# A graph message-passing kernel: the shift packed into the destination word, the self part kept in the record table's space, and eleven turns without a test

## The chip, the core and the metric

The kernel runs on one core of a Trainium2 chip. The metric is device time in microseconds, the median of several runs. The core has five engines with a queue each: PE (matmul), DVE (vector), ACT (scalar), POOL (here almost only indirect DMAs) and SP (DMAs and their waits). An engine executes its own queue in order; the queues meet at semaphores alone.

## What is computed

Inputs: 6,250 nodes with 128 features, and 200,000 edges sorted by destination, each with a source, four harmonics and a distance. Distances run to 48 and the cutoff is 6, so about one edge in eight gives a message.

```
h = relu(layernorm(x))
sc  = linear(h, sc_ws, sc_wv)         # self part
l1  = linear(h, lin1_ws, lin1_wv)     # gathered by source
weight = MLP(radial basis(distance))  # 8 -> 64 -> 64 -> 128, per edge
msg = products of l1[src], the 4 harmonics and weight   # 256 per edge
agg = segment_sum(msg, dst) / max(count, 1)
out = x + sc + alpha * linear(agg, lin2);  alpha = tanh(agg_s @ alpha_w)
```

The count of a node is over all its edges, those past the cutoff too.

## The kernel before

**Front.** `list_rows` on DVE picks the edges that matter (those within the cutoff, and one per destination that has none) in two parts. Each part has 125 rows of edges. Part 0 (776 per row) gives a list of edge numbers, by which POOL fetches eight-word records from a table in HBM (`first_records`, 96 indirect DMAs, twelve groups of eight). Part 1 (824 per row) is compacted on the chip. Its rows hold seven words per edge, four in `pay4` and three in `pay3` (distance, source with count, destination plus 1). An array `shift` says how far left each edge must go, and the network of ten steps (loop over `k`, L816 to L826) moves an edge by 2^k where bit k of its shift is set. A step computes the bit (L818), the bit times the shift (L819), the mask `took` in PSUM (L821), copies both payloads under the mask (L822, L823) and takes the shift along (L824). Between two steps, `between` runs other DVE work: the layernorm factors (`norm`) that ACT waits for in `lin1_out`, `add_self`, and the radial part (`radial`, `basis`, `windows`) of the first two groups of edges.

**Node part, beside the network.** PE, ACT and DVE normalise the nodes and multiply them by both linear layers. ACT copies each block's 256 columns out of PSUM into `lss`, a ring of two batches (L595). Its first half goes to the table `l1_tab` in HBM, its second half is added to `base` on DVE by `add_self` (L758, 13 instructions). ACT waits for that addition before it writes a ring place again.

**Placement.** After the network DVE zeroes what does not belong (L828, L833, L835). PE then places the 7 words by matmuls with one-hot tiles (`place_b`, L1230, 56 matmuls), DVE reads PSUM and unpacks (`placed_out`, L854 to L865), and SP stores the records. Meanwhile ACT clears `big`, which had held the tables and lists and becomes the accumulator `agg` (L627, L671). `messages` of group 0 writes to space that the payload occupied, so it must follow the placement.

**Edge loop.** Groups of 1,024 edges; this input has 25. A half is one group: `messages` (L975 to L994), `windows` and one-hot of the next group, four additions of PE's sums into `agg` (L1003, first of them here called A0), `radial` and `basis` of the group after next, whose source numbers (L926) start POOL's eight gathers (L472). A turn is two halves. `edge_loop` runs 11 turns here as a binary sum: a test for 16 and more (not taken, so a jump over three copies of the body), then 8 turns, a jump over the copy of 4, then 2 and 1. Three groups follow the turns. ACT, PE, POOL and SP have the same structure in their own queues.

**Jumps.** `each_chunk` tests, on PE and DVE, whether a second chunk has to be placed. It has not, so each jumps over six copies of the chunk's code. On PE a copy is 56 matmuls.

## Time and profile before

| | |
|---|---|
| median of 3 runs | 660.74 us (655.75 to 662.18) |
| the profiled execution, its own time | 658.81 us |
| its span in the trace | 657.1 us |
| mean granted PE clock | 0.815 of full speed |
| busy: PE, DVE, ACT, POOL | 417.3, 474.3, 210.9, 320.0 us |
| DMA | 34.38 MB |

The span falls into three stretches: the front up to the loop (0 to about 242 us), 25 groups (to about 620), and the last projection with the output (to 657). No engine is busy all the time; the last chain passes through all of them.

### The profile page before, as it was taken

Reading aid. Unit: us, or ns where it says so; the run is one execution under the profiler, and the core shown is the slowest. Engines: PE = TensorE matmul, PEld = TensorE weight load, DVE = VectorE, ACT = ScalarE, POOL = GpSimd, SP = SyncE. Lnnn points to the kernel's source line nnn. Section 1 sums busy time; section 2 is a strip of 40 time slices with the busy share of each in tenths; the row PEclk is TensorE's granted clock in tenths of the full one; section 3 lists DMA queues with packets and bytes.
Section 4 is the critical chain, followed back from the end, with each engine's and each line's share of the span. In section 5 each row is a group of like instructions: output and inputs, shape, how many; then the busy total and the mean of one; then the engine's idle time right before and its main releaser. Section 6 shows DMA issues by size and latency. Waiting matters only on the chain.

```text
span 657.1 us, 8525 instructions
## 1 busy us (share of the span) xinstructions
PE 417.3 (64%) x2183; PEld 329.4 (50%) x2183; DVE 474.3 (72%) x1095; ACT 210.9 (32%) x478; POOL 320.0 (49%) x336
## 2 busy tenths in 40 slices
PE   0523858570058927778677677777758677776495
PEld 0312645450036926556566555655547565554495
DVE  7988799999995147776777766667666786776345
ACT  3411434435114123333333333333333333333000
POOL 4006777777748006464645645465544454644000
PEclk9956576865556959797988897989797997979688
DMA  9970212221110011111111111111111111111024
GB/s 202 365 172 3 43 36 42 40 54 37 25 28 10 5 37 41 30 46 30 45 31 35 44 30 42 26 42 30 38 38 36 36 36 32 40 32 32 2 60 139
DMA packets 38936, 34.38 MB, mean 52 GB/s; under 512 B 15517, under 2 KB 34563, under 8 KB 38513
## 3 DMA queue, kind: packets, MB, share of 16 engines
q0 software_dynamic: 9472, 13.52, 9.2%
q1 hardware_dynamic: 22396, 13.96, 8.9%
q10 hardware_dynamic: 7020, 6.35, 3.0%
q8 instruction: 20, 0.33, 0.2%
q14 instruction: 28, 0.23, 0.1%
HBM read 23.32 MB, written 10.43 MB: 51 GB/s over the span
## 4 chain that ended last, share of the span: by engine, by line
DVE 31%; PE 26%; issue 16%; POOL 10%; ACT 7%; DMA 5%; DVEq 4%; POOLq 0%; ACTq 0%
POOL hT L472 9%; PE ps L1310 7%; DMA hT<-l_tab,src_g 5%; DVE work L823 5%; PE ps L1328 4%; PE ps L1304 4%; ACT work L636 3%; PE ps L1403 3%; DVEq L1125 3%; PE ps L1230 3%; PE ps L1301 2%; DVE work L822 2%; DVE big L819 2%; DVE big L824 2%; DVE ps L821 2%
## 5 line engine op out<-in xcount | busy, mean ns | idle before, releaser
L472 POOL DMA_INDIRECT hT<-l_tab,src_g x200 | 206.9, 1035 | 206.9 <-DVE src_g L926 151.3
L1328 PE MATMUL ps<-work 128*128 128x144 f32 x800 | 131.9, 311 | 53.0 <-DVE big L1003 25.2
L1328 PEld LDWEIGHTS ps<-work 128*128 128x128 f32 x800 | 111.8, 203 | 62.3 <-DVE big L1003 33.6
L477 POOL DMA_INDIRECT rec_st<-rec_tab,ids x96 | 105.5, 1099 | 72.8 <-DVE ids L876 43.8
L636 ACT ACTIVATE work<-hT,recw 128x128 f32<-128x128 f32 x200 | 61.1, 388 | 143.7 <-DMA hT<-l_tab,src_g 122.0
L1003 DVE TENSOR_TENSOR big<-big,ps 128x432 f32 x100 | 60.5, 605 | 49.5 <-PE ps L1331 37.3
L1310 PE MATMUL ps<-w,work 128*128 128x256 f32 x200 | 71.8, 522 | 17.2 <-ACT work L662 17.2
L1310 PEld LDWEIGHTS ps<-w,work 128*128 128x128 f32 x200 | 49.7, 261 | 54.2 <-ACT work L662 45.5
L1266 PE MATMUL ps<-wl,hT 128*128 128x256 f32 x98 | 36.6, 519 | 32.9 <-ACT lss L595 32.9
L1304 PE MATMUL ps<-work,w 128*128 128x512 f32 x50 | 37.4, 839 | 17.2 <-ACT work L660 17.2
L822 DVE COPY_PREDICATED work<-ps,work 125x4092 f32<-125x4092 int32 (+9 forms) x10 | 43.0, 4302 | 0.3
L1266 PEld LDWEIGHTS ps<-wl,hT 128*128 128x128 f32 x98 | 21.6, 250 | 42.6 <-ACT lss L595 40.6
L975 DVE TENSOR_TENSOR work<-hT,recw 128x768 f32<-128x768 f32 x25 | 24.0, 958 | 26.0 <-issue 25.1
L595 ACT ACTIVATE lss<-ps,a_norm 128x256 f32<-128x256 f32 x49 | 22.2, 476 | 48.3 <-DVE base L758 23.7
L1301 PE MATMUL ps<-rbfT,w 64*128 64x128 f32 x200 | 31.9, 305 | 9.0 <-ACT rbfT L656 9.0
L1298 PE MATMUL ps<-ident,rbf 128*64 128x128 f32 x25 | 7.0, 282 | 43.3 <-DVE rbf L950 43.3
L1301 PEld LDWEIGHTS ps<-rbfT,w 64*128 64x128 f32 x200 | 26.6, 204 | 14.4 <-ACT rbfT L656 14.4
L998 DVE TENSOR_TENSOR work<-iota,dloc 128x1152 f32<-128x1152 f32 x25 | 33.8, 1351 | 0.0
L823 DVE COPY_PREDICATED work<-ps,work 125x3069 f32<-125x3069 int32 (+9 forms) x10 | 32.4, 3244 | 0.0
L1331 PE MATMUL ps<-work,cnt 128*128 128x144 bf16 x200 | 29.7, 231 | 0.0
L666 ACT ACTIVATE work<-work 128x1152 bf16<-128x1152 f32 x25 | 28.8, 1151 | 0.9 <-DVEq L1152 0.9
L662 ACT ACTIVATE work<-ps 128x512 f32<-128x512 f32 x25 | 14.9, 597 | 39.6 <-PE ps L1304 39.6
(194 smaller groups left out, 669.3 us busy)
## 6 DMA issues: line engine op xcount, KB each, us to landing
hT<-l_tab,src_g POOLq DMA_INDIRECT x200, 2.6
base<-in_x SPq DMA_DIRECT2D x4, 768.0 KB, 13.5
l_tab<-lss ACTq DMA_DIRECT2D x12, 256.0 KB, 2.3
rec_tab<-big ACTq DMA_DIRECT2D x1, 2716.0 KB
out_x<-base SPq DMA_DIRECT2D x6, 448.0 KB
rec_st<-rec_tab,ids POOLq DMA_INDIRECT x96, 2.4
work<-in_edge_attr SPq DMA_DIRECT2D x1, 1442.0 KB
big<-in_edge_attr SPq DMA_DIRECT2D x1, 1358.0 KB
```

Source lines behind the costliest of these rows:

```text
L472: po.indirect_dma_start(gath[:, s, t, :], None, l1_tab, bass.IndirectOffsetOnAxis(src_g[:, s, t:t + 1], 0)).then_inc(s_gat[s], 16)
L477: po.indirect_dma_start(rec_st[:, g, REC * t:REC * t + REC], None, rec_tab, bass.IndirectOffsetOnAxis(ids[:, G * g + t:G * g + t + 1], 0)) ...
L636: ins = nc.scalar.activation(gsh0[:, t, :], gath[:, s, t, :], ACT.Copy, scale=recw[:, s, t, SH:SH + 1])
L822: did(v.copy_predicated(pay4[:, 0:w - far, :], took[:, 0:w - far].unsqueeze(2).broadcast_to([ROWS, w - far, W4]), pay4[:, far:w, :]))
L823: did(v.copy_predicated(pay3[:, :, 0:w - far], took[:, 0:w - far].unsqueeze(1).broadcast_to([ROWS, W3, w - far]), pay3[:, :, far:w]))
L998: return v.tensor_tensor(hot[:, s, :, :], iota[:, :].unsqueeze(1).broadcast_to([P, G, WIN]), dloc[:, s, :].unsqueeze(2).broadcast_to([P, G ...
L1003: return v.tensor_tensor(part, part, ps_s[q % 2], ALU.add)
L1266: mm(ps_ls[b % 2], node, wl[:, :], start=True, stop=True).then_inc(s_lp, 1)
L1301: last = mm(ps_z[:, P * j:P * (j + 1)], w1[:, j, :], rbfT[:, :], start=True, stop=True)
L1304: mm(ps_z, w2[:, :], h1[:, :], start=True, stop=True).then_inc(s_z2, 1)
L1310: last = mm(ps_w[s][:, 2 * j:2 * j + 2, :], h2[:, P * j:P * (j + 1)], w3[:, :, :], start=True, stop=True)
L1328: mm(ps_s[q % 2][:, c, :], msg[:, 2 * q + t, P * c:P * (c + 1)], hot[:, s, 2 * q + t, :], start=(t == 0), stop=(t == 1))
```

## The change

1. *Network.* The shift goes into bits 13 and up of the destination word, `dst_shift`, the third word of `pay3`. One instruction packs it ahead of the steps (waited for through `s_lists`). A step is then a mask (bit 13 + k of the moved word, written to PSUM) and the two copies. After the network one instruction keeps the valid words (`kept`), and the payload is cleared in seven instructions, one per word, each with its own count on `s_pay`; PE waits for each word.
2. *Self part.* `lin1_to` lets ACT write both halves into `big`, where the record table was: the ring for `l1_tab`, and a place of its own for each self block. `add_self` goes out of the network; two additions (3,072 and 3,200 columns) follow the payload. ACT first waits (`s_rtab`) until the record table is written to HBM.
3. *Order.* `radial(0)` moves from step 5 to 4, `basis(0)`, `radial(1)` and `windows(0)` to step 6, the one-hot to 7, `basis(1)` to 8. `messages` of a group moves to the end of the half before; that of group 0 stands ahead of `placed_out`. `gsh0`, `dot` and `msg` have space outside the payload.
4. *ACT.* It clears `big` in five pieces after the first radial chains, and reads the placed words out of PSUM (`placed_read`), in DVE's place. PE waits for `s_placed`, which ACT now raises.
5. *Turns.* Part 1 has at least 12 groups by a maximum (`MIN_B`), so `FIXED` = 11 turns run without a test. All binary copies stand behind one test, `loops_n > fixed`.

Cut to its core:

```diff
+MIN_B = 12
+FIXED = (LEAD + MIN_B - 2) // 2
-        def edge_loop(engine, name, loops_n, turn, step):
+        def edge_loop(engine, name, loops_n, turn, step, fixed=FIXED):
+            with engine.Fori(0, fixed) as k:
+                turn(k)
             done = engine.alloc_register(name)
-            engine.reg_mov(done, 0)
+            engine.reg_mov(done, fixed)
...
-            with engine.If(loops_n >= MANY):
+            with engine.If(loops_n > fixed):
                 for length in TURNS:
-                    if length >= MANY:
-                        some(length)
+                    some(length)
             engine.sem_inc(step, 1)
-            for length in TURNS:
-                if length < MANY:
-                    some(length)
...
-                    act.wait_ge(s_base, B - 1)
...
-                    nc.scalar.activation(lss[:, B % 2, b % XB, :], ps_ls[b % 2], ACT.Copy, scale=a_norm[:, b:b + 1]).then_inc(s_lsb, 1)
+                    nc.scalar.activation(lin1_to(b), ps_ls[b % 2].rearrange("p (k c) -> p k c", k=2), ACT.Copy, scale=a_norm[:, b:b + 1]).then_inc(s_lsb, 1)
...
+            late_weights()
+            act.wait_ge(s_lists, 1)
+            nc.scalar.memzero(big[:, SELF_END:place_at]).then_inc(s_zero, 1)
+            nc.scalar.memzero(big[:, place_end:FC * AGGW]).then_inc(s_zero, 1)
             hot_copy(0, 0)
-            act.wait_ge(s_placed, 1)
             times_first(0, 0, 0)
+            act.wait_ge(s_pay, 1)
+            nc.scalar.memzero(big[:, place_at:place_end]).then_inc(s_zero, 1)
...
+            for k in range(2):
+                act.wait_ge(s_base, k + 1)
+                nc.scalar.memzero(big[:, 0:SELF_HALF] if k == 0 else big[:, SELF_HALF:SELF_END]).then_inc(s_zero, 1)
...
+            placed_read(0)
+            each_chunk(act, groups_b, lambda c: GB * c, CHB, placed_read)
+            act.sem_inc(s_placed, 1)
...
-                    link(v.tensor_scalar(bit[:, far:w], shift[:, far:w], k, 1, ALU.logical_shift_right, ALU.bitwise_and))
-                    link(v.tensor_tensor(move[:, far:w], bit[:, far:w], shift[:, far:w], ALU.mult))
                     if q == 1:
-                        link(v.tensor_tensor(took[:, 0:w - far], move[:, far:w], shift[:, 0:w - far], ALU.is_ge))
+                        link(v.tensor_scalar(took[:, 0:w - far], dst_shift[:, far:w], 13 + k, 1, ALU.logical_shift_right, ALU.bitwise_and))
                         did(v.copy_predicated(pay4[:, 0:w - far, :], took[:, 0:w - far].unsqueeze(2).broadcast_to([ROWS, w - far, W4]), pay4[:, far:w, :]))
-                        did(v.copy_predicated(pay3[:, :, 0:w - far], took[:, 0:w - far].unsqueeze(1).broadcast_to([ROWS, W3, w - far]), pay3[:, :, far:w]))
-                    link(v.tensor_tensor(shift[:, 0:w - far], shift[:, 0:w - far], move[:, far:w], ALU.max))
+                        link(v.copy_predicated(pay3[:, :, 0:w - far], took[:, 0:w - far].unsqueeze(1).broadcast_to([ROWS, W3, w - far]), pay3[:, :, far:w]))
...
-                if k <= 5:
-                    add_self(2)
-                if k == 6:
-                    add_self()
...
+            dve.wait_ge(s_lsb, NBLK)
+            for lo, hi in ((0, NBLK // 2), (NBLK // 2, NBLK)):
+                v.tensor_tensor(base[:, lo:hi, :], base[:, lo:hi, :], self_part[:, lo:hi, :], ALU.add).then_inc(s_base, 1)
+            messages(0, 0, 0, own)
             placed_out(0)
...
-            dve.wait_ge(s_zero, 2)
+            dve.wait_ge(s_zero, 5)
...
-                messages(g, s, i, own)
...
+                if following:
+                    messages(g + 1, 1 - s, i + s, own)
...
-                    pe.wait_ge(s_pay, 1 if words == W4 else 2)
                     for f in range(words):
+                        pe.wait_ge(s_pay, f + 1 if words == W4 else W4 + f + 1)
...
             each_chunk(pe, groups_b, lambda c: GB * c, CHB, place_b)
+            pe.wait_ge(s_placed, 1)
```

Three places in the order of the queues. First DVE, the start of the network with its first step; before, `big` is `shift` and its helpers and `work` the payload:

```order
L810 SCALAR_TENSOR_TENSOR big<-big,pad_off 125x824
L818 TENSOR_SCALAR big<-big 125x1023
L819 TENSOR_TENSOR big<-big 125x1023
L821 TENSOR_TENSOR ps<-big 125x1023
L822 COPY_PREDICATED work<-ps,work 125x4092
L823 COPY_PREDICATED work<-ps,work 125x3x1023
L824 TENSOR_TENSOR big<-big 125x1023
L749 RECIPROCAL rstd<-std 128x4
L750 TENSOR_TENSOR a_norm<-a_in,rstd 128x4
L758 TENSOR_TENSOR base<-base,lss 128x512 x2
L818 TENSOR_SCALAR big<-big 125x1022
```

The same place of the changed kernel:

```order
L832 SCALAR_TENSOR_TENSOR big<-big,pad_off 125x824
L837 SCALAR_TENSOR_TENSOR work<-big,work 125x824
L844 TENSOR_SCALAR ps<-work 125x1023
L845 COPY_PREDICATED work<-ps,work 125x4092
L846 COPY_PREDICATED work<-ps,work 125x3x1023
L779 RECIPROCAL rstd<-std 128x4
L780 TENSOR_TENSOR a_norm<-a_in,rstd 128x4
L844 TENSOR_SCALAR ps<-work 125x1022
```

The last row of each is the start of the second step. A step goes from six instructions to three, and the two additions to `base` are gone from between the steps.

Second DVE, from the end of the network. Before:

```order
L828 SCALAR_TENSOR_TENSOR big<-big,end_place 125x1024
L833 SCALAR_TENSOR_TENSOR work<-big,work 125x4096
L835 SCALAR_TENSOR_TENSOR work<-big,work 125x3072
L1105 TENSOR_LOAD plan
L1105 ISA x2
L1106 TENSOR_LOAD plan
L1106 ISA x2
L1107 TENSOR_LOAD plan
L1107 ISA x2
L854 COPY rec_b<-ps 128x128x4
L856 CAST packed<-ps 128x128
L857 TENSOR_SCALAR last_dst<-ps,after_last 128x128
```

After:

```order
L858 SCALAR_TENSOR_TENSOR work<-big,end_place,work 125x1024
L860 SCALAR_TENSOR_TENSOR work<-work 125x1024 x4
L863 SCALAR_TENSOR_TENSOR work<-work 125x1024 x3
L1124 TENSOR_LOAD plan
L1124 ISA x2
L1125 TENSOR_LOAD plan
L1125 ISA x2
L1126 TENSOR_LOAD plan
L1126 ISA x2
L1129 TENSOR_TENSOR base<-base,big 128x3072
L1129 TENSOR_TENSOR base<-base,big 128x3200
L997 TENSOR_TENSOR work<-hT,recw 128x768
```

The two wide clearings are seven narrow ones. The additions to `base` and the first product of `messages` (L997) stand where `placed_out` began; `placed_out` follows them without reading PSUM.

Third ACT, from the last radial activation to the loop. Before, L288 and L281 are the tests of `edge_loop`:

```order
L660 ACTIVATE work<-ps 128x512
L662 ACTIVATE work<-ps 128x512
L671 ACTIVATE big<-big 128x9960
L666 ACTIVATE work<-work 128x1152
L636 ACTIVATE work<-hT,recw 128x128 x8
L288 COMPARE_AND_BRANCH
L281 ISA
L281 COMPARE_AND_BRANCH
```

After, up to the first read of the placed words:

```order
L667 ACTIVATE work<-ps 128x512
L616 ACTIVATE wagg<-wv 64x32 x3
L677 ACTIVATE big<-big 128x2016
L678 ACTIVATE big<-big 128x9448
L671 ACTIVATE work<-work 128x1152
L641 ACTIVATE xT_sq<-hT,recw 128x128 x8
L682 ACTIVATE big<-big 128x512
L687 ACTIVATE big<-big 128x4096
L687 ACTIVATE big<-big 128x3200
L701 TENSOR_LOAD plan
L701 ISA x2
L695 ACTIVATE rec_b<-ps 128x128x4
```

One clearing (and an earlier one of 9,312 columns ahead of the radial chains) is five, the products of group 0 come ahead of the end of the placement, and the reads of PSUM follow the clearings.

## Rows read from the trace of the kernel before

**Rows 1.** The page: the span, and the chain that ended last by engine

```profile
span 657.1 us, 8525 instructions
...
DVE 31%; PE 26%; issue 16%; POOL 10%; ACT 7%; DMA 5%; DVEq 4%; POOLq 0%; ACTq 0%
```

**Rows 2.** Groups by line on DVE, 75.2 to 199: busy us, mean ns, idle before

```profile
L822 DVE COPY_PREDICATED work<-ps,work 125x4092 f32<-125x4092 int32 (+9 forms) x10 | 43.0, 4302 | 0.3
...
L821 DVE TENSOR_TENSOR ps<-big 125x1023 int32<-125x1023 int16 (+9 forms) x10 | 11.3, 1132 | 0.3
L758 DVE TENSOR_TENSOR base<-base,lss 128x512 f32<-128x512 f32 (+1 forms) x13 | 8.1, 663 | 0.2
L819 DVE TENSOR_TENSOR big<-big 125x1023 int16<-125x1023 int16 (+9 forms) x10 | 6.6, 657 | 0.3
L824 DVE TENSOR_TENSOR big<-big 125x1023 int16<-125x1023 int16 (+9 forms) x10 | 6.2, 622 | 0.0
L818 DVE TENSOR_SCALAR big<-big 125x1023 int16<-125x1023 int16 (+9 forms) x10 | 4.4, 435 | 0.1
```

**Rows 3.** Timeline of DVE, the network's ends: start, us, engine, line

```profile
75.29 0.43 DVE L818 TENSOR_SCALAR big<-big 125x1023 int16<-125x1023 int16 x1
...
88.34 0.42 DVE L818 TENSOR_SCALAR big<-big 125x1022 int16<-125x1022 int16 x1
...
197.30 0.17 DVE L968 TENSOR_REDUCE span_i<-ps 128x1 int32<-128x8 f32 x1 [1.06 <-PE ps L1323]
...
198.20 1.28 DVE L828 SCALAR_TENSOR_TENSOR big<-big,end_place 125x1024 int16<-125x1024 int16 x1
```

**Rows 4.** Timeline of PE, radial chain and placement

```profile
198.43 0.39 PE L1298 MATMUL ps<-ident,rbf 128*64 128x128 f32 x1 [1.17 <-DVE rbf L950]
...
208.27 20.36 PE L1230 MATMUL ps<-work 125*128 125x128 f32 x112
```

**Rows 5.** Timeline, from the placement to the loop's first addition

```profile
223.31 0.69 DVE L854 COPY rec_b<-ps 128x512 f32<-128x512 f32 x1 [16.10 <-PE ps L1230]
...
229.93 0.28 DVE L865 CAST rec_b<-unpacked 128x128 f32<-128x128 int32 x1
...
235.51 0.58 PE L1318 MATMUL ps<-recw,first_row 128*128 128x4 f32 x2 [6.89 <-issue]
236.33 0.96 DVE L975 TENSOR_TENSOR work<-hT,recw 128x768 f32<-128x768 f32 x1 [6.12 <-issue]
...
245.05 0.60 DVE L1003 TENSOR_TENSOR big<-big,ps 128x432 f32 x1 [1.98 <-PE ps L1331]
```

**Rows 6.** Windows: busy of PE, PEld, DVE, ACT, POOL; PE clock, DMA

```profile
208.00:229.00 21.00, 20.63 (x114) 20.35 (x112) 1.02 (x3) 8.80 (x2) 4.75 (x6) 0.99 0.04 5
```

**Rows 7.** Timeline, after the eighth turn: DVE and PE

```profile
487.66 0.96 DVE L975 TENSOR_TENSOR work<-hT,recw 128x768 f32<-128x768 f32 x1 [4.34 <-issue]
...
491.83 0.58 PE L1318 MATMUL ps<-recw,first_row 128*128 128x4 f32 x2 [3.22 <-issue]
```

**Rows 8.** Timeline of DVE in the loop: an addition, and a back edge

```profile
319.91 0.60 DVE L1003 TENSOR_TENSOR big<-big,ps 128x432 f32 x1 [1.38 <-issue]
...
388.65 0.96 DVE L975 TENSOR_TENSOR work<-hT,recw 128x768 f32<-128x768 f32 x1 [0.83 <-issue]
```

**Rows 9.** Timeline of ACT, the clearing beside the placement

```profile
207.24 8.51 ACT L671 ACTIVATE big<-big 128x9960 uint32<-128x9960 uint32 x1 [2.60 <-DVE work L835]
```

**Rows 10.** The page's groups: ACT's products, eight to a group of edges

```profile
L636 ACT ACTIVATE work<-hT,recw 128x128 f32<-128x128 f32 x200 | 61.1, 388 | 143.7 <-DMA hT<-l_tab,src_g 122.0
```

**Rows 11.** Timeline of POOL's gathers ahead of the loop and in it

```profile
188.36 1.02 POOL L472 DMA_INDIRECT hT<-l_tab,src_g  x1 [6.95 <-DVE src_g L926]
...
200.60 4.16 POOL L477 DMA_INDIRECT rec_st<-rec_tab,ids  x1 [0.30 <-issue]
...
213.33 0.94 POOL L477 DMA_INDIRECT rec_st<-rec_tab,ids  x1 [0.30 <-issue]
...
246.96 0.94 POOL L472 DMA_INDIRECT hT<-l_tab,src_g  x1 [32.70 <-DVE src_g L926]
```

169 lines of the change are left out of this document (92 added, 77 removed).

## The prediction

> **What bounds the kernel now.** I read the page first [rows 1]. DVE leads the last chain with 31% and PE follows with 26%, so no single engine is the answer and each stretch must be read alone. The groups by line and the timeline of DVE show the front. From 75.29 to 198.20 DVE is in the network almost without a gap. The larger part of that is the two copies under the mask (L822 alone has 43.0 us), which the change leaves as they are. The rest is what the change is about [rows 2, 3]. Then the end of the network meets PE: the clearing starts at 198.20, but PE begins the placement only at 208.27, because its queue holds the radial chain of group 1, which waited for `basis(1)` in the last step [rows 4]. The placement lasts 20.4 us, to 228.6. DVE sees the first four words done at 223.31 and is through with unpacking at 230.2. Its loop work then starts at 236.33, after 6.12 us in which it waits for nothing, and PE starts at 235.51 after 6.89 us of the same. The first sum reaches `agg` at 245.05 (A0) [rows 5]. From there on 25 groups follow at about 15 us each, through a ring of gathers, ACT and PE which the change does not touch. So the question is how much earlier A0 of group 0 comes, and whether the loop keeps its pace.
>
> **Network.** Busy time that goes: L818 4.4, L819 6.6, L821 11.3, L824 6.2 and L758 8.1, 36.6 us [rows 2]. Each mask of the new form is one instruction over the same columns, also written to PSUM as 32-bit words. The trace has no instruction just like it. Between the bounds of L818 (16-bit in SBUF, 435 ns) and L821 (written to PSUM, 1,132 ns) I take L821, since it shares the destination. That adds 11.3 us, with 4.4 as the lower bound. The upper bound is the clearing-type row L828, 1,280 ns or 12.8 us [rows 3]. The second copy is now waited for before the next instruction. L824 overlapped its end by about 0.15 us per step, so I add 1.9 for ten steps with their gaps. Packing the shift is one instruction on 824 columns, 1.0 us by L828's 1.28 for 1,024. In the last step DVE idled 1.06 us for PE (L968) [rows 3]; with `windows` two steps earlier that wait is covered. Sum: −36.6 + 11.3 + 1.9 + 1.0 − 1.1 = −23.5. The starts of the rows in the timeline give a little more than busy time does (a first step lasts 75.29 to 88.34 [rows 3]), and I use −24. The network ends near 174.2 instead of 198.2. ACT cannot hold it up: `norm` needs deviations that ACT has ready after one round, and the wait of ACT for the additions to `base` is gone.
>
> The Trainium skill has a rule on the mask: in "VectorE: DVE Perf Modes", under "Why PSUM operands drop a tier", an operand in PSUM takes two of the fast modes away, and 32-bit data then goes at one element a cycle. L821 fits that. By L818's rate instead the network would be 6.9 us shorter.
>
> **Start of the placement.** It needs the first cleared word and a free PE. The word: 174.2 + 1.28 (`kept`) + 1.28 (L828 twice [rows 3]) = 176.8. PE: from the first matmul of the radial chain to the placement behind it was 198.43 to 208.27, 9.8 us, and the basis was written 0.2 us before, so 10.1 [rows 4]. `basis(1)` now ends one step earlier. A first step of 13.05 us [rows 3] becomes one of about 10, and the last has half its columns, so 5.0. PE is free at 174.2 − 5.0 + 10.1 = 179.3 and is still the later one. From the end of the network to the placement: 10.1 before, 5.1 after, −5.0. The words arrive every 1.28 us and PE needs about 3.7 us for each of the first four (15 us by 223.31), so the seven narrow clearings are never waited for. The placement runs from 179.3 to 199.7. Its clock was 0.99 on average [rows 6], right behind the radial chain, and that chain still leads into it.
>
> **From the placement to A0.** Before: 228.6 to 245.05, 16.4 us [rows 4, 5]. Three things go. The unpacking and its reads: ACT reads PSUM in about 1 us, and PE needs only that. `messages(0)` is done before. And one of two far jumps: PE idled 6.89 us over a jump past six chunks and one past three loop bodies; a single far jump in the loop (after the eighth turn) left 4.34 us on DVE and 3.22 on PE [rows 7]. I take 3.5 for the one that stays. PE can start its loop at 203.2, and ACT's word that all is read comes between 201 and 204. First addresses on PE, then `windows`, the one-hot and four register loads on DVE lie ahead of A0. The loads alone left 1.38 us [rows 8], all of it about 4. So A0 is at 207.3, 7.6 us after the placement. −8.8.
>
> The Trainium skill says in "Runtime: NRT & Kernel Launch", "Instruction fetch mechanics", that a taken branch to a target outside the window of fetched pages must wait for a DMA of that page. The 4.34 us behind the far jump [rows 7] against 0.83 at a back edge [rows 8] agree.
>
> **What must be hidden.** *DVE*: eight narrow instructions end at 184.4, the two additions (8.1 us, by L758 [rows 2]) at 192.5, `messages(0)` about 5 us later, 197.5, 2 us ahead of the placement's end. *ACT*: free when PE starts the last matmuls of the chain, about 175.6; 11,464 columns at 8.51 us per 9,960 [rows 9] are 9.8 us, a copy and eight products of 0.388 [rows 10] some 4 more, to 190; then 7,808 columns, 6.7 us, gated by the second addition at 192.5. It ends at 197 to 198. If ACT or DVE slips by more than 2 us, A0 slips with it. *POOL*: this is the closest. Its gathers for group 1 waited until 188.36 for the source numbers; now they come before it is free, and it goes 6.65 us sooner [rows 11]. Its records ended at 214.3, slowed by calls of up to 4.16 us. So it is done at 207.6, or near 202 (sixteen calls of 0.94 + 0.30 from 181.7) if those slow calls do not recur, plus about 1.4 us of register loads. The gathers of group 2 started 1.9 us after A0 (246.96); with A0 at 207.3 they are wanted at 209.2 and POOL is ready at 209.0 at the latest. It does not bind, but it caps what more DVE could save at about 1 us, unless its calls run faster.
>
> **Loop.** The sequence of DVE within a turn stays; only the back edge moves, from ahead of `messages` to behind it. In its new place DVE waits for PE in every other half anyway, so 0. The far jump after turn 8 goes, and one of the same kind comes after turn 11: 0, with −3.5 to +1 for the range. SP's store and loads come earlier by the same shift.
>
> **Sum.** −24.0 − 5.0 − 8.8 = −37.8. The profiled execution would go from 658.81 to 621.0. The median of the runs is 1.9 us above it, so 660.74 − 37.8 = 622.9.
>
> **Rivals.**
> (a) *Forecast*, 617 to 628: 0.62.
> (b) *Less, because a hidden piece shows.* POOL's slow calls [rows 11] came while DVE ran its widest clearings; eight narrow ones, two long additions and `messages(0)` now lie beside POOL. With four more slow calls of 3 us, gathers of group 2 start 8 to 10 us late and the gain is 28 to 30: 631 to 633. ACT's chain of clearings behind the two additions can do the same on a smaller scale. For it: slack is 0 to 2 us everywhere. Against: the calls beside the network's long copies were mostly of the normal length. 0.17.
> (c) *More.* The mask at L818's rate (−6.9), POOL without slow calls (cap at 43), and the jump after turn 11 partly covered (−3.5): 612 to 617. 0.13.
> (d) *Slower.* The turn's body begins at another address, and its back edge comes to cost what a far jump costs. The back edge left 0.83 us on DVE [rows 8], the far jump 4.34 [rows 7]. Eleven times 4.3 are 47 us, against 37.8 of gain: 670. It decides from 3.5 us per turn on. Against it: body and loop form are the same size as in the eight turns that ran without a stall. 0.04. (The Trainium skill, "Runtime: NRT & Kernel Launch", "Instruction fetch mechanics", gives the window as two pages; a body that straddled it would stall so.)
> (e) *It does not do what it says.* If the count of groups asked for more than 11 turns, the binary copies would run as well. The trace shows 25 groups (200 products [rows 10]), which is exactly 11 turns and three halves, so this can only come from the front: gain under 20, 640 to 655. 0.04.
>
> **How the numbers follow.** Range: (a), (b) and most of (c) are 612 to 634, somewhat over 8 in 10, with the scatter of the runs (655.75 to 662.18) inside. A change of under 1% is about what a measurement of this kernel cannot tell from none; that is 654 to 667. Faster by over 1%: (a) to (c) and most of (e), 0.94. Within 1%: 0.02. Slower: (d), 0.04.
>
> **What would show it.** Mask rows near 1.13 us each, and a network of 97 to 99 us instead of 122.9. The placement starting some 5 us after the network's end, released by PE's own chain; at full clock. A0 at 207 ± 4, with DVE's and PE's idle before it at one jump's length. POOL's gathers of group 2 within 2 us of the source numbers, or the calls before them ending after 208 if (b) is right. Starts of `messages` 15.0 to 15.5 us apart and one long pause, after the eleventh turn. I am wrong at the root if that pause appears in every turn, or if the network's copies (L822, L823) themselves become slower.

## The result, and the profile of the changed kernel

| | before | changed |
|---|---|---|
| median of the runs, us | 660.0 (655.75 to 662.18) | 626.0 (620.83 to 629.95) |
| ratio | | 0.9488, 95% interval 0.9403 to 0.9573 |
| profiled execution, us | 658.81 | 620.83 |
| its span, us | 657.1 | 619.1 |

The kernel before ran once more beside the changed one, so its median here is of four runs. The changed kernel, measured once more beside later experiments, had a median of 624.4. By the medians the gain is 34 us the first time and 37 the second, where 37.8 were forecast. The page of the changed kernel: its span, and the chain that ended last by engine and by line.

```profile
span 619.1 us, 8384 instructions
...
POOL 27%; PE 23%; DVE 16%; issue 16%; ACT 7%; DMA 5%; DVEq 4%; POOLq 0%; ACTq 0%
POOL rec_st L484 14%; POOL hT L479 13%; PE ps L1334 7%; DMA hT<-l_tab,src_g 5%; PE ps L1352 5%; ACT xT_sq L641 4%; PE ps L1328 3%; PE ps L1428 3%; DVEq L1146 3%; PE ps L1325 2%; DVE big L1025 2%; ACT work L667 1%; ACT work L665 1%; DVE big L851 1%; DVE big L850 1%
```

POOL had 10% of that chain [rows 1] and now has 27%. That points at an engine which the forecast held to be just off the path, but it is a hint and no more: in the second measurement of the same kernel, with the same slow call, POOL has 11%. There the chain passes through PE's placement where it passes here through POOL's slow call. The groups by line on DVE, 75 to 199 us (busy us, mean ns, idle before), answer to [rows 2]:

```profile
L845 DVE COPY_PREDICATED work<-ps,work 125x4092 f32<-125x4092 int32 (+9 forms) x10 | 43.0, 4304 | 0.3
L846 DVE COPY_PREDICATED work<-ps,work 125x3069 f32<-125x3069 int32 (+9 forms) x10 | 32.4, 3239 | 0.0
L844 DVE TENSOR_SCALAR ps<-work 125x1023 int32<-125x1023 int32 (+9 forms) x10 | 11.2, 1118 | 0.2
L860 DVE SCALAR_TENSOR_TENSOR work<-work 125x1024 f32<-125x1024 f32 x4 | 8.0, 2100 | 0.0
L1129 DVE TENSOR_TENSOR base<-base,big 128x3072 f32<-128x3072 f32 (+1 forms) x2 | 6.8, 3471 | 0.0
L863 DVE SCALAR_TENSOR_TENSOR work<-work 125x1024 f32<-125x1024 f32 x3 | 3.5, 1271 | 0.0
```

The four instructions of a step beside the copies are gone, the masks cost 1,118 ns each, and the copies are what they were. The timeline of DVE, from the end of the network to `messages` of group 2 (start, us, engine, line; `L997` is the first instruction of `messages`, `L1025` an addition into `agg`), answers to [rows 3, 5]:

```profile
173.78 1.28 DVE L858 SCALAR_TENSOR_TENSOR work<-big,end_place,work 125x1024 f32<-125x1024 int16 x1
175.10 8.01 DVE L860 SCALAR_TENSOR_TENSOR work<-work 125x1024 f32<-125x1024 f32 x4
182.96 3.54 DVE L863 SCALAR_TENSOR_TENSOR work<-work 125x1024 f32<-125x1024 f32 x3
186.36 6.81 DVE L1129 TENSOR_TENSOR base<-base,big 128x3072 f32<-128x3072 f32 x2
193.03 1.00 DVE L997 TENSOR_TENSOR work<-hT,recw 128x768 f32<-128x768 f32 x1
...
205.73 0.60 DVE L1025 TENSOR_TENSOR big<-big,ps 128x432 f32 x1 [1.37 <-PE ps L1355]
...
211.20 0.96 DVE L997 TENSOR_TENSOR work<-hT,recw 128x768 f32<-128x768 f32 x1 [0.76 <-issue]
...
230.10 0.17 DVE L963 TENSOR_TENSOR cut<-cosv 128x8 f32<-128x8 f32 x1 [8.42 <-ACT cosv L657]
...
232.98 0.96 DVE L997 TENSOR_TENSOR work<-hT,recw 128x768 f32<-128x768 f32 x1 [0.73 <-issue]
```

A0 is at 205.73, 39.3 us earlier than before. `messages` of group 1 starts at 211.20, that of group 2 at 232.98: 21.8 us for one group, with 8.42 us in which DVE waits for ACT. In the kernel before, group 2 started at 265.80, so only 32.8 of the 39.3 us are left there (trace of the kernel before):

```profile
265.80 0.96 DVE L975 TENSOR_TENSOR work<-hT,recw 128x768 f32<-128x768 f32 x1 [0.87 <-issue]
```

PE in the changed kernel, same stretch (answers to [rows 4]), then the first of ACT's products for group 2:

```profile
178.93 20.36 PE L1254 MATMUL ps<-work 125*128 125x128 f32 x112
201.08 0.38 PE L1342 MATMUL ps<-recw,first_row 128*128 128x4 f32 x2 [1.79 <-ACTq L704]
...
213.67 1.99 PE L1334 MATMUL ps<-w,work 128*128 128x256 f32 x8 [0.69 <-ACT work L667]
...
231.08 0.40 PE L1322 MATMUL ps<-ident,rbf 128*64 128x128 f32 x1 [7.98 <-DVE rbf L972]
...
237.36 3.78 PE L1334 MATMUL ps<-w,work 128*128 128x256 f32 x8 [0.69 <-ACT work L667]
```

```profile
227.28 2.44 ACT L641 ACTIVATE xT_sq<-hT,recw 128x128 f32<-128x128 f32 x8 [13.67 <-DMA hT<-l_tab,src_g]
```

ACT waited 13.67 us for the gathers of group 2. The sines of group 3 stand behind these products in ACT's queue, so `basis(3)` on DVE and the radial chain on PE waited with them. The last two PE rows show one more thing: PE's granted clock was 1.00 from 205 to 225 us and 0.50 (the level of 1.2 GHz) from 225 to 240, so that the eight matmuls that took 1.99 us one group earlier took 3.78. This followed PE's 7.98 us of idle, but it can't be put down to POOL: in three of the runs below where POOL is on time (no last records, no self additions, earlier basis) PE waits at most 1.2 us at a time there, and the same eight matmuls take 3.78 us too. The timeline of POOL tells why the gathers were late (`L484` fetches records, `L479` gathers for a group; group 1's begin at 176.19, group 2's at 214.53):

```profile
165.36 0.94 POOL L484 DMA_INDIRECT rec_st<-rec_tab,ids  x1 [0.30 <-issue]
...
174.10 1.78 POOL L484 DMA_INDIRECT rec_st<-rec_tab,ids  x1 [0.30 <-issue]
176.19 18.67 POOL L479 DMA_INDIRECT hT<-l_tab,src_g  x1 [0.30 <-issue]
195.16 0.94 POOL L479 DMA_INDIRECT hT<-l_tab,src_g  x1 [0.30 <-issue]
...
214.53 0.95 POOL L479 DMA_INDIRECT hT<-l_tab,src_g  x1 [0.30 <-issue]
```

One call of POOL, normally 0.94 us, took 18.67. It lies beside DVE's run of seven clearings, two self additions and the first product of `messages(0)` (L997), which have two inputs in SBUF each and follow each other without a gap. It ends at 194.86, 0.83 us after L997 ends (194.03); the next instruction, L999, has its second input in PSUM. ACT's long clearing lies beside the call as well:

```profile
193.90 0.47 DVE L999 TENSOR_TENSOR work<-hT,ps 128x256 f32<-128x256 f32 x1
...
177.93 8.07 ACT L678 ACTIVATE big<-big 128x9448 uint32<-128x9448 uint32 x1
```

The slow calls before were of 4.16 us [rows 11] and 2.96. In that trace they lie beside the two wide clearings, one call to each, and end 0.8 us after them (204.76 after 203.94, 208.02 after 207.21):

```profile
199.51 4.43 DVE L833 SCALAR_TENSOR_TENSOR work<-big,work 125x4096 f32<-125x4096 int16 x1
203.86 3.35 DVE L835 SCALAR_TENSOR_TENSOR work<-big,work 125x3072 f32<-125x3072 int16 x1
205.06 2.96 POOL L477 DMA_INDIRECT rec_st<-rec_tab,ids  x1 [0.31 <-issue]
```

### The profile page after: what moved, and what is told of

The parts are those of the page before. It is cut to its first block, busy times and chain, and to the rows that moved or that the text cites. A ratio compares the mean times of both kernels' runs of the same rounds, so it can differ in the third digit from the quotient of the medians.

```text
span 619.1 us, 8384 instructions
## 1 busy us (share of the span) xinstructions
PE 414.4 (67%) x2183; PEld 326.3 (53%) x2183; DVE 461.7 (75%) x1057; ACT 211.3 (34%) x484; POOL 326.0 (53%) x336
## 4 chain that ended last, share of the span: by engine, by line
POOL 27%; PE 23%; DVE 16%; issue 16%; ACT 7%; DMA 5%; DVEq 4%; POOLq 0%; ACTq 0%
POOL rec_st L484 14%; POOL hT L479 13%; PE ps L1334 7%; DMA hT<-l_tab,src_g 5%; PE ps L1352 5%; ACT xT_sq L641 4%; PE ps L1328 3%; PE ps L1428 3%; DVEq L1146 3%; PE ps L1325 2%; DVE big L1025 2%; ACT work L667 1%; ACT work L665 1%; DVE big L851 1%; DVE big L850 1%
## 5 line engine op out<-in xcount | busy, mean ns | idle before, releaser
L479 POOL DMA_INDIRECT hT<-l_tab,src_g x200 | 223.3, 1117 | 162.0 <-DVE src_g L948 105.8
L1352 PE MATMUL ps<-work,msg 128*128 128x144 f32 x800 | 130.6, 309 | 47.9 <-DVE big L1025 26.8
L1352 PEld LDWEIGHTS ps<-work,msg 128*128 128x128 f32 x800 | 110.4, 201 | 57.7 <-DVE big L1025 35.5
L484 POOL DMA_INDIRECT rec_st<-rec_tab,ids x96 | 95.1, 991 | 72.8 <-DVE ids L898 43.8
L641 ACT ACTIVATE xT_sq<-hT,recw 128x128 f32<-128x128 f32 x200 | 61.1, 388 | 135.2 <-DMA hT<-l_tab,src_g 134.9
L1025 DVE TENSOR_TENSOR big<-big,ps 128x432 f32 x100 | 60.5, 605 | 46.8 <-PE ps L1355 31.7
L1328 PE MATMUL ps<-work,w 128*128 128x512 f32 x50 | 37.7, 846 | 17.2 <-ACT work L665 17.2
L1290 PE MATMUL ps<-wl,hT 128*128 128x256 f32 x98 | 32.8, 466 | 24.1 <-ACT big L601 23.8
L1290 PEld LDWEIGHTS ps<-wl,hT 128*128 128x128 f32 x98 | 19.2, 221 | 32.7 <-ACT big L601 30.7
L1325 PEld LDWEIGHTS ps<-rbfT,w 64*128 64x128 f32 x200 | 26.5, 204 | 14.4 <-ACT rbfT L661 14.4
L601 ACT ACTIVATE big<-ps,a_norm 128x256 f32<-128x256 f32 x49 | 21.7, 477 | 35.7 <-DVE a_norm L780 26.3
L997 DVE TENSOR_TENSOR work<-hT,recw 128x768 f32<-128x768 f32 x25 | 24.0, 960 | 12.4 <-issue 11.8
```

Source lines behind the costliest of these rows:

```text
L479: po.indirect_dma_start(gath[:, s, t, :], None, l1_tab, bass.IndirectOffsetOnAxis(src_g[:, s, t:t + 1], 0)).then_inc(s_gat[s], 16)
L484: po.indirect_dma_start(rec_st[:, g, REC * t:REC * t + REC], None, rec_tab, bass.IndirectOffsetOnAxis(ids[:, G * g + t:G * g + t + 1], 0)) ...
L641: ins = nc.scalar.activation(gsh0[:, t, :], gath[:, s, t, :], ACT.Copy, scale=recw[:, s, t, SH:SH + 1])
L1025: return v.tensor_tensor(part, part, ps_s[q % 2], ALU.add)
L1290: mm(ps_ls[b % 2], node, wl[:, :], start=True, stop=True).then_inc(s_lp, 1)
L1325: last = mm(ps_z[:, P * j:P * (j + 1)], w1[:, j, :], rbfT[:, :], start=True, stop=True)
```

## Experiments: is it POOL, and what holds its call

**Theory 1**: DVE's instructions with two inputs in SBUF hold POOL's call off, POOL is late by about 7 us, and `messages` of group 2 is what waits. **Rivals**: the call is held by something else (ACT's clearing of 8.07 us, which runs from 177.93 to 186.0, or the DMA queue); or POOL's lateness costs nothing, because PE and the additions into `agg` bound the entry.

Only three of the edited kernels below ran beside the changed kernel itself. The others ran on other chips and are compared with its 626.0 and 624.4; the intervals of their ratios partly overlap with its own, so there the starts in the traces weigh more than the times.

*Move POOL's work out of the way.*

```diff
             sources(0, 0)
-            first_records(LEAD - 2)
             sources(1, 1)
-            first_records(LEAD - 1)
...
+            late = [(g, t) for g in (LEAD - 2, LEAD - 1) for t in range(G)]
+            for g in range(2, 2 + 2 * EASED):
+                sources(g, g % 2)
+                for g1, t in [late.pop(0) for _ in range(min(3, len(late)))]:
+                    one_record(g1, t)
...
```

SP's stores of these two lists move behind its third turn.

> Edit of the changed kernel: POOL's sixteen record gathers of groups 10 and 11, which stand around its gathers of group 1, move behind its gathers of groups 2 to 7, three at a time; SP stores these two lists after its third turn. Nothing else moves. Theory 1 (DVE's long instructions with two inputs in SBUF hold POOL's calls off, and the lateness of POOL is what messages(2) waits for): the gathers of group 1 fall at 165 to 176, before the held stretch, all near 1.25 us each; the gathers of group 2 start with the source numbers, near 207, instead of 214.5; messages(2) starts near 225 instead of 233; PE is not idle for 8 us and its clock does not drop, which is worth up to 2 us more; time 616 to 619 against 626 of the changed kernel. Rival (PE and the additions into agg bound the entry, POOL's lateness costs nothing): POOL early as said, time 625 to 627. Rival (the records in the turns now delay the gathers of groups 3 to 7, since 8 + 3 calls are 13.7 us of an interval of 15): 620 to 626, with DVE waiting on gathers in the first three turns.

Measured: 619.05 us (617.88 to 620.4), ratio 0.940 (0.9351 to 0.945). A0 came at 206.69, no earlier than in the changed kernel, but `messages(2)` at 226.59. POOL waits for the source numbers, 32.68 us, as it did before the change. The timeline of POOL in this run (`L484` is here the gather):

```profile
174.06 1.78 POOL L484 DMA_INDIRECT hT<-l_tab,src_g  x1 [0.30 <-issue]
208.52 0.94 POOL L484 DMA_INDIRECT hT<-l_tab,src_g  x1 [32.68 <-DVE src_g L959]
```

*Leave out eight of POOL's calls.* The output is then not the right one: group 10's edges count twice and group 11's not at all.

```diff
+                of = min(g, LEAD - 2)
...
             sources(1, 1)
-            first_records(LEAD - 1)
```

> Edit of the changed kernel: POOL leaves out the eight record gathers of group 11, and SP stores group 10's records as those of group 11 (group 11's edges are left out, group 10's count twice; the output differs by that). It takes 10 us off POOL's queue between group 1's and group 2's gathers and changes nothing on DVE, ACT or PE. Theory 1: gathers of group 2 start near 207 instead of 214.5, messages(2) near 225, time 616 to 619 against 626. Rival (POOL's lateness costs nothing): 625 to 627. The long call of group 1's first gather stays at 18 to 19 us under both.

Measured: 615.36 us, ratio 0.9329 (0.9279 to 0.9379); `messages(2)` at 227.41, the gathers of group 2 at 208.83. It is a little below the expected 616 to 619. It does about what the move does, with no instruction of DVE, ACT or PE changed. The held call is still there, 16.63 us.

*Leave out the self additions.* The output lacks the self part.

```diff
-                v.tensor_tensor(base[:, lo:hi, :], base[:, lo:hi, :], self_part[:, lo:hi, :], ALU.add).then_inc(s_base, 1)
+                dve.sem_inc(s_base, 1)
```

> Edit of the changed kernel: the two additions of the self part into base (two instructions, 6.8 us on DVE) are left out, and only their signals are given (the output lacks the self part). Theory 1 (DVE's two-input instructions hold POOL's call): the call of 18.67 us starts at 176.2 beside the clearings and ends with them near 186.5 to 187, so some 10 to 11 us long; POOL then is through with group 11's records near 206.5, gathers of group 2 start near 207, time 616 to 619. Rival (the call is held by ACT's long clearings of 8 us, 177.9 to 186, or by the DMA queues): it would be as long as before where the queue is the cause, or have ended at 186 already; time 625 to 627. If the additions hold POOL but POOL's lateness costs nothing: short call, 625 to 627.

Measured: 618.05 us, ratio 0.9349 (0.9281 to 0.9416). The call is 6.6 us shorter, as long as the additions were:

```profile
176.36 12.05 POOL L479 DMA_INDIRECT hT<-l_tab,src_g  x1 [0.30 <-issue]
```

ACT's clearing still ended at 186.2, so the call's end at 188.41 is not ACT's. It comes 0.82 us after the end of DVE's L997 (187.59), as in the changed kernel:

```profile
186.65 0.94 DVE L997 TENSOR_TENSOR work<-hT,recw 128x768 f32<-128x768 f32 x1
```

A0 stays (205.84 against 205.73), so the 6.8 us of additions cost nothing on DVE itself: what they cost, 6 to 8 us of time, they cost through POOL.

The next four ran on one chip, the changed kernel among them.

> The changed kernel once more, unedited, on the same chip as the next three: 624 to 628 under every theory; the first gather of group 1 again 18 to 19 us long and ending with the self additions near 195. It is the measure for the differences of a few us between these kernels.

Measured: 624.41 us, ratio 0.9448 (0.9397 to 0.95); one gather of group 1 of 16.67 us, gathers of group 2 from 212.89, `messages(2)` at 231.93.

*A wait behind each of the nine instructions.*

```diff
                                                op0=ALU.is_gt, op1=ALU.mult).then_inc(s_pay, 1)
+                        dve.wait_ge(s_pay, f + 1)
...
                                                op0=ALU.is_gt, op1=ALU.mult).then_inc(s_pay, 1)
+                        dve.wait_ge(s_pay, W4 + f + 1)
...
                 v.tensor_tensor(base[:, lo:hi, :], base[:, lo:hi, :], self_part[:, lo:hi, :], ALU.add).then_inc(s_base, 1)
+                dve.wait_ge(s_base, 1 if lo == 0 else 2)
```

> Edit of the changed kernel: DVE waits for the end of each of the seven clearings and the two self additions before it issues the next; the same instructions, forms and data. Theory 1a (POOL's call is held because DVE's two-input instructions follow each other without a gap): with nine gaps the gathers of group 1 pass one or two per gap, none longer than about 4 us, group 2's gathers start with the source numbers near 208, and the time is 617 to 620, the waits themselves costing under 1 us on DVE, which has slack before the placement ends. Theory 1b (held as long as such instructions run, gaps of some tens of ns are not enough): the call stays at 18 to 19 us, 625 to 628. Rival (ACT's long clearings or the DMA queue hold the call): also 18 to 19 us, 625 to 628.

Measured: 617.87 us (617.73 to 619.65), ratio 0.9364 (0.9316 to 0.9411), 6.5 us below the changed kernel beside it. POOL beside the clearings (the first five rows) and beside the additions:

```profile
176.16 1.79 POOL L479 DMA_INDIRECT hT<-l_tab,src_g  x1 [0.30 <-issue]
178.25 1.82 POOL L479 DMA_INDIRECT hT<-l_tab,src_g  x1 [0.30 <-issue]
180.37 1.87 POOL L479 DMA_INDIRECT hT<-l_tab,src_g  x1 [0.30 <-issue]
182.55 1.84 POOL L479 DMA_INDIRECT hT<-l_tab,src_g  x1 [0.30 <-issue]
184.70 0.95 POOL L479 DMA_INDIRECT hT<-l_tab,src_g  x1 [0.30 <-issue]
...
189.72 3.73 POOL L484 DMA_INDIRECT rec_st<-rec_tab,ids  x1 [0.30 <-issue]
193.76 3.22 POOL L484 DMA_INDIRECT rec_st<-rec_tab,ids  x1 [0.30 <-issue]
...
208.84 0.94 POOL L479 DMA_INDIRECT hT<-l_tab,src_g  x1 [4.37 <-DVE src_g L950]
```

The same instructions with the same data now hold a call for one instruction at most: 1.8 to 1.9 us beside the clearings of 2.1, 3.2 to 3.7 beside the additions of 3.5. The rival that something other than DVE holds it is out, as ACT's long clearing ran the same (8.08 us, from 177.90) and POOL made the same calls.

*Clear with copies under a mask, as in the network.* The source is one zero, and the profile names the instruction COPY_PREDICATED_SCALAR. The mask lies in PSUM, where PE writes, so PE starts only when both copies are through.

```diff
-                    for f in range(W4):
-                        v.scalar_tensor_tensor(out=pay4[:, :, f], in0=kept, scalar=float(2 ** 13) - 0.5, in1=pay4[:, :, f],
-                                               op0=ALU.is_gt, op1=ALU.mult).then_inc(s_pay, 1)
...
+                    link(v.tensor_scalar(took[:, 0:w], pay3[:, 2, :], float(2 ** 13) - 0.5, None, ALU.is_lt))
+                    v.copy_predicated(pay4[:, :, :], took[:, 0:w].unsqueeze(2).broadcast_to([ROWS, w, W4]),
+                                      nothing[0:ROWS, 0:1].unsqueeze(2).broadcast_to([ROWS, w, W4]))
...
```

> Edit of the changed kernel: the unkept places of the payload are cleared by the network's form of instruction, a copy under a mask in PSUM, of a zero, in two instructions (4 words, 3 words) instead of seven two-input products; PE may start only when both are through, since the mask lies where it writes. By the network's rows the mask takes 1.23, the copies 4.3 and 3.3 us, so DVE is through near 184 instead of 186.5, and the placement starts near 184 instead of 178.9: 5 us later. Theory 1 (it is the two-input form that holds POOL's calls): six gathers of group 1 pass beside the copies at about 1.25 us each, one is held by the self additions for about 7 us, group 2's gathers start with the source numbers, and messages(2) comes 5 us later than without any stall: time 621 to 624. Rival (any long run of DVE, or ACT's clearings, hold the call): first gather again over 14 us, and the later placement adds up to it, 629 to 632.

Measured: 627.16 us (625.49 to 628.2), ratio 0.9494. POOL behaved as theory 1 said: seven gathers passed beside the copies at 0.94 us, and the two calls beside the additions took

```profile
185.09 3.79 POOL L481 DMA_INDIRECT hT<-l_tab,src_g  x1 [0.30 <-issue]
189.18 3.09 POOL L486 DMA_INDIRECT rec_st<-rec_tab,ids  x1 [0.30 <-issue]
```

The time is 3 us above the 621 to 624 that were expected. The two copies took 4.80 and 3.62 us, not the 4.3 and 3.3 of the network's means over shrinking widths. The placement started at 184.97, 6.0 us late, and A0 at 212.95, 7.2 late; `messages(2)` came at 232.84, so POOL's 6 us were won and lost again in front of A0. Why the median is still 2.8 us above the changed kernel beside it, with `messages(2)` at nearly the same place, stays open.

*The same with the mask in SBUF,* so that PE starts after the first copy.

```diff
-                    link(v.tensor_scalar(took[:, 0:w], pay3[:, 2, :], float(2 ** 13) - 0.5, None, ALU.is_lt))
+                    link(v.tensor_scalar(no_edge[:, 0:w], pay3[:, 2, :], float(2 ** 13) - 0.5, None, ALU.is_lt))
...
```

> As the run before, but the mask is written to SBUF, so that PE can start after the first copy, near 180.7 instead of 178.9. If the copy under a mask that lies in SBUF takes as long as one with its mask in PSUM and holds POOL no more than it (theory 1 in its narrow form: only arithmetic with two inputs in SBUF holds the calls), six gathers pass near 1.25 us, and the time is 618 to 621. If every DVE instruction that reads SBUF twice holds them (mask and source both in SBUF), the first gather is again over 14 us and the time 626 to 629. Rival (DVE's form is not the cause): over 14 us as well, in this run and in the one before.

Measured: 617.38 us (617.0 to 620.47), ratio 0.9345 (0.93 to 0.939). Seven gathers passed at 0.94 us. The call beside the additions was held over both of them this time:

```profile
185.07 7.86 POOL L481 DMA_INDIRECT hT<-l_tab,src_g  x1 [0.30 <-issue]
```

It ends at 192.93, again 0.82 us after the end of DVE's L998, the first product of `messages(0)`. So these copies of a zero under a mask do not hold POOL, wherever the mask lies; this says nothing of one with a whole tensor as source and its mask in SBUF. At the boundary between two additions a call gets in at one time (3.79 and 3.09) and not at another (7.86). With a wait between them all calls got in.

## Experiments: what each part of the change is worth

*The network's steps as before, all else as changed.* Shift and destination are packed behind the steps instead of ahead of them.

```diff
-                        link(v.tensor_scalar(took[:, 0:w - far], dst_shift[:, far:w], 13 + k, 1, ALU.logical_shift_right, ALU.bitwise_and))
+                        link(v.tensor_scalar(bit[:, far:w], shift[:, far:w], k, 1, ALU.logical_shift_right, ALU.bitwise_and))
+                        link(v.tensor_tensor(move[:, far:w], bit[:, far:w], shift[:, far:w], ALU.mult))
+                        link(v.tensor_tensor(took[:, 0:w - far], move[:, far:w], shift[:, 0:w - far], ALU.is_ge))
...
+                        link(v.tensor_tensor(shift[:, 0:w - far], shift[:, 0:w - far], move[:, far:w], ALU.max))
...
```

> Edit of the changed kernel: the network's steps are put back to the form before (shift bit, product, comparison for the mask, two copies, maximum on the 16-bit shift; 28.5 us of busy time for the mask's four instructions in ten steps), and shift and destination are packed once, behind the network; all else stays as changed, the order of the other work between the steps too. By the prediction's terms: the ten masks of now (11.2 us) and the packing stay replaced by 28.5 and the packing, and 1.9 us of the overlap come back, so the network ends 28.5 - 11.2 - 1.9 = 15.4 us later and the time is 641 against 626. POOL is 15 us ahead of DVE then: by theory 1 its gathers of group 1 come before the clearings, the held call goes to a record gather or is gone, and the gathers of group 2 start within 2 us of the source numbers, so that 7 us are won back: 634 to 636. Rival (POOL's lateness costs nothing): 641 to 642.

Measured: 636.07 us, ratio 0.9646 (0.9593 to 0.9699). Network and packing end 17.7 us later (191.47), the placement starts 16.1 and `messages(1)` 16.9 us later. The time grows by only 10 to 12, because POOL's gathers of group 2 now wait for the source numbers (6.31 us) and not the other way round. The held call is there with its full length, 18.73 us, on a record gather at 193.87; with so much slack on POOL it delays nothing.

*The order of the radial work as before.*

```diff
-                if k == 4:
+                if k == 5:
                     radial(0, 0, 0, own)
-                if k == 6:
+                if k == 8:
                     basis(0, 0, own, first=True)
+                    hot_tiles_b(0)
                     radial(1, 1, 0, own)
+                if k == 9:
                     windows(0, 0)
-                if k == 7:
                     one_hot_of(0, 0)
                     spans(0, 0)
-                    hot_tiles_b(0)
-                if k == 8:
                     basis(1, 1, own)
```

> Edit of the changed kernel: radial, basis and windows of the first two groups stand in the network's steps where they stood before (radial(0) in step 5, basis(0) and radial(1) in 8, windows, one-hot and basis(1) in 9). The prediction put 5.0 us on this move: PE comes free 10 us after the network's end instead of 5, so the placement, A0 and messages(1) start 5 us later than in the changed kernel, near 184, 211 and 216. By the prediction's sum the time is 629 to 631 against 624.4 to 626.0. Theory 1 (POOL decides messages(2)): POOL's queue is what it was, the gathers of group 2 start at 213 to 215 as in the changed kernel, and messages(2) is at most 1 us later, so that the 5 us are hidden: 624 to 627.

Measured: 624.63 us (623.59 to 627.67), ratio 0.9495 (0.9425 to 0.9564). The placement started at 184.34 and A0 at 211.26, 5.5 us late. `messages(2)` started at 232.93, where the changed kernel has 232.98. All of it is hidden behind POOL, whose call is held for 18.52 us and whose gathers of group 2 start at 214.76.

*The old order and the nine waits*, both edits as shown above.

> The run before with DVE's nine waits between the clearings and additions, so that POOL is on time. Theory 1: now the 5 us of the old order show, less 1.2 us by which DVE binds in the run with the waits alone (617.9): 621 to 623, faster than the old order without waits although placement and A0 start at the same time in both. Rival (POOL does not matter): the same as the run before it, 629 to 631.

Measured: 622.74 us (620.87 to 623.83), ratio 0.9449, which is 4.9 above the run with the waits alone (made on another chip); A0 at 212.62, `messages(2)` at 231.83, 4.6 us later than with the waits alone. Once POOL is on time the 5 us show.

*The turns in their binary form.*

```diff
...
-            with engine.Fori(0, fixed) as k:
-                turn(k)
-            engine.reg_mov(done, fixed)
+            engine.reg_mov(done, 0)
...
-            with engine.If(loops_n > fixed):
+            with engine.If(loops_n >= MANY):
...
+            for length in TURNS:
+                if length < MANY:
+                    some(length)
```

> Edit of the changed kernel: the eleven fixed turns go back to the binary form of before (8, 2 and 1 turns, behind tests that jump past the bodies not run). The prediction put 3.5 us on the far jump at the loop's entry and nothing on the rest: 628 to 630 against 624.4 to 626.0, the long interval of messages back at the end of turn 8 and gone after turn 11 or there too, with the last body's end. Theory 1: POOL is late anyway, but has the same jump behind its last record gather, so 2 to 4 us: 626 to 629. Rival (the entry's jumps are all covered): 624 to 626.

Measured: 621.84 us (618.92 to 625.91), ratio 0.9422 (0.9349 to 0.9495), no more than the changed kernel, where 626 to 630 were expected. Both signs of the far jump are there: PE ahead of its loop, and after the eighth turn an interval of 19.77 us between `messages` where its neighbours have 14 to 16. What is not there is a cost at `messages(2)`, 233.11, although A0 came at 210.35, 4.6 us late: POOL's gathers of group 2 started at 213.77, between the 214.53 and 212.89 of the changed kernel's two traces.

```profile
206.31 0.58 PE L1345 MATMUL ps<-recw,first_row 128*128 128x4 f32 x2 [7.04 <-issue]
```

*The best version tried:* the records in the turns, and `basis(1)` one step earlier.

```diff
                     hot_tiles_b(0)
-                if k == 8:
                     basis(1, 1, own)
```

> The changed kernel with the sixteen late record gathers moved into the first turns (as in the run of that name) and basis(1) one step earlier in the network. With POOL out of the way the placement decides: it waits for PE's radial chain at 178.9, which then ends before the first cleared word (173.8 + 1.28 + 2.0 = 177.2), so the placement and all behind it come 1.7 us earlier, where DVE and ACT follow: 616 to 618 against 619.1 of the run with the records alone and 624.4 to 626.0 of the changed kernel. Rival (messages(0) and the unpacking on DVE, which end at 201.5, bind as much as PE): no gain over the records alone, 618.5 to 620.

Measured: 617.76 us (616.09 to 620.27, six runs), ratio 0.9373 (0.932 to 0.9426). The placement started at 177.38 and `messages(2)` at 225.77, 0.8 us earlier than with the records alone. By time this is one with the waits alone (617.87) and the mask in SBUF (617.38): all three are about 7 us below the changed kernel, and none can be told from the others.

One table holds the front of these runs, each row from the one traced execution of its kernel. `messages(2)` follows the gathers of group 2 by 17.3 to 19.3 us in all fourteen. With POOL on time these gathers start 1.8 to 2.3 us after A0, and `messages(2)` follows A0 by 19.2 to 20.8, however late A0 is. In the four where POOL was late the gathers start 3.4 to 8.8 us after A0, and `messages(2)` stands at 232 to 233 whatever A0 is:

| run | A0 | gathers of group 2 | `messages(2)` | A0 to `messages(2)` |
|---|---|---|---|---|
| before | 245.05 | 246.96 | 265.80 | 20.8 |
| changed | 205.73 | 214.53 | 232.98 | 27.3 |
| changed, again | 205.42 | 212.89 | 231.93 | 26.5 |
| records in the turns | 206.69 | 208.52 | 226.59 | 19.9 |
| no last records | 206.93 | 208.83 | 227.41 | 20.5 |
| no self additions | 205.84 | 208.09 | 226.14 | 20.3 |
| waits between | 206.92 | 208.84 | 227.28 | 20.4 |
| clearing by copies | 212.95 | 214.86 | 232.84 | 19.9 |
| mask in SBUF, copies | 207.97 | 209.88 | 228.15 | 20.2 |
| old order | 211.26 | 214.76 | 232.93 | 21.7 |
| old order, waits | 212.62 | 214.54 | 231.83 | 19.2 |
| binary turns | 210.35 | 213.77 | 233.11 | 22.8 |
| old network | 221.99 | 223.91 | 241.53 | 19.5 |
| records in the turns, earlier basis | 205.38 | 207.21 | 225.77 | 20.4 |

## Why the forecast came out as it did

- **Network (forecast −24.0, end at 174.2).** It ended at 173.78. The masks were priced at 1,132 ns and took 1,118; the value taken from the row with the same destination held. Undone alone, network and packing end 17.7 us later by the experiment, where the terms gave 15.4.
- **Start of the placement (forecast 179.3).** 178.93, with PE's radial chain as the later one, as said. The clearings were mis-sized: 1.28 us each was taken from a row over contiguous words, and the four with a stride of four words took 2.1. The first word came at 177.2 all the same, and PE did not wait. The two additions, priced at 8.1, took 6.8. The term of 5.0 us is confirmed by the two runs with the old order (5.5 at A0, 4.9 in time with POOL free).
- **From the placement to A0 (forecast 7.6 us, A0 at 207.3).** 6.4 us, A0 at 205.73. The far jump that was said to stay on PE (3.5) was not seen: PE waited 1.79 us for ACT's word. The idle of 6.89 us before [rows 5] was not two equal jumps: with the binary form back it is 7.04, of which 1.79 are the wait for ACT's word, so the loop's entry had 5.3 us, and the jump past the chunks fits under ACT's reads.
- **POOL: the step that failed.** It said that the gathers of group 2 "are wanted at 209.2 and POOL is ready at 209.0 at the latest", and that it does not bind. They started at 214.53. The bound at 209.0 was 181.7 for POOL's start on group 1 plus 27.3 for sixteen calls and the register loads, with the slow calls of before carried over as they were. POOL started on group 1 at 176.19, 5.5 us before that, and needed 38.3 us. The early start bought next to nothing, because the end of the held call is set by DVE: a call is held until DVE's running instruction ends and, where the next such instruction follows without a gap, often until that one ends too. Two wide clearings became ten instructions in a row (seven clearings, two additions, the first product of `messages(0)`), and a loss of about 5 us one of 17.7. Rival (b) had this place and these instructions in it, but priced four slow calls of 3 us, a lateness of 8 to 10 us and a gain of 28 to 30. The lateness was 5.6 to 6.9 us (against 1.9 us behind A0), and since A0 was 1.6 us earlier than forecast, the gain was 34 to 37.
- **Loop (forecast 0).** From `messages(2)` to `messages(24)` the profiled executions need 340.2 us before, and 336.1 and 341.5 in the two of the changed kernel: no change beyond their own spread. The pause moved from the eighth turn to the eleventh, as said; the interval there is 18.3 us. The profiled execution of the changed kernel is the fastest of its four runs, so that its 620.83 beside the forecast of 621.0 is luck: 6.5 us more went by from A0 to `messages(2)` than before, and 1.5 gained beyond the forecast at A0, 4.1 in the loop and 1.1 behind it made up for them.
- **Rivals (d) and (e).** No turn but the eleventh shows the pause, and the eleven turns run as said.
- **The sum.** With 20.8 us from A0 to `messages(2)` the forecast A0 of 207.3 would give 228.1, a gain of 37.7. Measured are 32.8 and 33.9 at that place. The four fastest runs with all work done (records in the turns, waits, mask in SBUF, earlier basis) reach 225.8 to 228.2 there and 617.4 to 619.1 us in all, gains of 40.5 to 44.0 us over the kernel before beside them. Without POOL's lateness the sum of the terms, 37.8, is thus right to some 2 us at `messages(2)` (37.6 to 40.0 gained there) and 3 to 6 too low by the medians; where the rest is gained was not followed up. What was lost is POOL's. The forecast time came close because these misses are of opposite sign.

## What to carry to other kernels

When an engine's slow calls lie beside another engine's work, do not carry their length over: ask which instruction of the other engine they follow, and price them by the length of the unbroken run that stands there after the change. When the call began mattered little here; when the run ended decided. Undoing parts one by one undervalues them where a wait hides them: the order measured as nothing, and as 4.9 us once POOL was on time; the loop's entry, 4.6 us at A0, measured as nothing too. And in a queue of POOL, calls that nobody needs yet belong behind those that someone waits for; here that move was worth 5 to 7 us.

## What the runs showed of the hardware

- A gather of POOL (0.94 us alone) beside DVE's unbroken run of float32 instructions with two inputs in SBUF took 18.67 us; with nine waits between the same instructions the calls took 1.8 to 3.7 us. In three traces (changed, no self additions, mask in SBUF) the held call ended 0.82 or 0.83 us after the last of these instructions. Beside the two copies of a zero under a mask (4.80 and 3.62 us) seven calls took 0.94.
- The Trainium skill, "SBUF — State Buffer", "Who interferes with whom", says that such an instruction of DVE contends with reads of GpSimd, but that `tensor_tensor` was seen not to stall descriptor-making DMAs, which it puts down to the write side. The runs here differ: without the two `tensor_tensor` additions the call is 6.6 us shorter. The measurement decides for this kernel. That the winner keeps the port for a whole instruction, as the page has it, agrees with calls held for 1.8 to 1.9 us beside clearings of 2.1 and 3.2 to 3.7 beside additions of 3.5.
- What stays open is why a call passes the boundary between two such instructions at some times and not at others. No run here tells it.
- The clearing of 1,024 float32 words with a stride of four words took 2.1 us, that of contiguous words 1.27. A mask of 1,024 columns took 1.23 us into PSUM and 0.69 into SBUF. By that, an estimate, the network's ten masks would be some 5 us shorter in SBUF; it was not tried, and whether its copies then hold POOL is not known.
- With nine waits between instructions of 1.3 to 3.5 us the first product behind them started at 196.20 instead of 193.03: 1.2 us by the waits, and one idle of 1.94 us ahead of the additions. In the queue's order three register loads stand at that place, which DVE issued under running clearings before; that they are the idle is argued from the order, not tested.
